# Attention's small per-tile factor operations moved from VectorE to GpSimd, on eight cores

### Which function is being tuned?

```python
q_c = _rms_norm(x @ wq_down.T, q_norm_w)
kv_c = _rms_norm(x @ wkv_down.T, kv_norm_w)
k_nope, v = kv_up[..., :D_NOPE], kv_up[..., D_NOPE:]      # kv_up = kv_c @ wkv_up.T, 16 heads
scores = jnp.einsum('bqhd,bkhd->bhqk', q, k) * scale      # q, k: 128 + 64 (rope) columns
scores = jnp.where(causal[None, None], scores, -jnp.inf)
probs = jax.nn.softmax(scores.astype(jnp.float32), axis=-1)
out = jnp.einsum('bhqk,bkhd->bqhd', probs, v)
x = _layernorm(x + out.reshape(bs, seq_len, NH * D_V) @ wo.T)
x = _layernorm(x + shared_and_routed_mlp(x))
```

### What does the change do?

For tiles of more than one group GpSimd makes the weighted sum (a product, then one or two additions; the accumulating form is gone) and the scaling of fac. VectorE keeps the reciprocal, now two iterations after the tile's end, and waits there for GpSimd's sum (c_tot); GpSimd waits for the reciprocal (c_rcp). Tiles of one group keep VectorE's reciprocal, with a semaphore of their own (c_fac1). GpSimd's queue is reordered for this: each later load of key and value weights is issued behind a head's last tile, and the output weights are loaded behind head 1 and no longer behind head 0.

```diff
--- before.py
+++ after.py
@@ -617,7 +617,7 @@
         top = sbC("top", [128, 16], F32)
         tot = sbC("tot", [128, 16], F32)
         rcp = sbC("rcp", [128, 16], F32)
-        junk = sbC("junk", [128, 4], F32)
+        prod = sbC("prod", [128, 64], F32)
         pS = [ps(f"pSC{i}", [128, 1024], stC) for i in range(2)]
         pB = ps("pBC", [128, 512], stC)
         pT = ps("pTC", [128, 512], stC)
@@ -633,6 +633,10 @@
         c_exp = sem("c_exp")
         c_wgt = sem("c_wgt")
         c_fac = sem("c_fac")
+        c_fac1 = sem("c_fac1")
+        c_tot = sem("c_tot")
+        c_rcp = sem("c_rcp")
+        c_pstep = sem("c_pstep")
         c_step = sem("c_step")
         c_b = sem("c_b")
         c_be = sem("c_be")
@@ -702,14 +706,45 @@
             gps.dma_start(tri[:], trim).then_inc(c_msk, 16)
             for i in range(2):
                 gps.dma_start(qp_sl[i][64:128, :], qpm).then_inc(c_msk, 16)
+            def factors(n):
+
+                G, tile = groups[n][3], groups[n][5]
+                cc = tile_cols(n)
+                o = 4 * (tile % 16)
+                u = tot[:, tile % 16:tile % 16 + 1]
+                step.done(gps.tensor_tensor(prod[:, o:o + G], fac[:, cc], ssum[:, cc],
+                                            ALU.mult))
+                if G == 4:
+                    step.done(gps.tensor_tensor(prod[:, o:o + 2], prod[:, o:o + 2],
+                                                prod[:, o + 2:o + 4], ALU.add))
+                if G == 3:
+                    step.done(gps.tensor_tensor(prod[:, o:o + 1], prod[:, o:o + 1],
+                                                prod[:, o + 2:o + 3], ALU.add))
+                gps.tensor_tensor(u, prod[:, o:o + 1], prod[:, o + 1:o + 2],
+                                  ALU.add).then_inc(c_tot, 1)
+                gps.wait_ge(c_rcp, 6 * groups[n][0] + tile % 8 + 1)
+                gps.tensor_scalar(fac[:, cc], fac[:, cc], rcp[:, tile % 16:tile % 16 + 1],
+                                  0.0, ALU.mult, ALU.add).then_inc(c_fac, 1)
+
             for h in range(1, 4):
-                load_wkg(h)
-            gps.wait_ge(c_pv, NG)
-            for db in range(4):
-                gps.dma_start(W[:, db * 8192:(db + 1) * 8192],
-                              wo_[db]).then_inc(t_wo[db], 16)
-            for h in range(4, NH):
-                load_wkg(h)
+                if h < 3:
+                    load_wkg(h)
+            step = Step(gps, c_pstep)
+            n_wgt = 0
+            for n in range(NGRP):
+                h = groups[n][0]
+                if ends_tile(n) and groups[n][3] > 1:
+                    n_wgt += 1
+                    gps.wait_ge(c_wgt, n_wgt)
+                    factors(n)
+                if n % NG == NG - 1:
+                    if h + 3 < NH:
+                        load_wkg(h + 3)
+                    if h == 1:
+                        gps.wait_ge(c_pv, NG)
+                        for db in range(4):
+                            gps.dma_start(W[:, db * 8192:(db + 1) * 8192],
+                                          wo_[db]).then_inc(t_wo[db], 16)
 
         def c_pe():
             def build(h, k, dst):
@@ -846,7 +881,10 @@
                     h, t, g, G, width, tile = groups[n - 3]
                     c = col(n - 3) - G + 1
                     sca.wait_ge(c_pv, n - 2)
-                    sca.wait_ge(c_fac, tile + 1)
+                    if G > 1:
+                        sca.wait_ge(c_fac, 6 * h + tile % 8 + 1)
+                    else:
+                        sca.wait_ge(c_fac1, 2 * h + tile % 8 - 5)
                     if G > 1:
                         sca.activation(acc[tile % 2][:], pO[tile % 2][:, 0:128], AF.Copy,
                                        scale=fac[:, c:c + 1]).then_inc(c_o1, 1)
@@ -858,7 +896,6 @@
 
         def c_dve():
             step = Step(vec, c_step)
-            n_wgt = 0
             n_o1 = 0
             for n in range(NGRP + 3):
                 if n < NGRP:
@@ -877,22 +914,15 @@
                     vec.wait_ge(c_t, n - 1)
                     vec.tensor_copy(Pt[n % 2][:, 0:width],
                                     pT[:].bitcast(BF16)[:, 0:width]).then_inc(c_te, 1)
-                if ends_tile(n - 1):
-                    h, t, g, G, width, tile = groups[n - 1]
+                if ends_tile(n - 1) and groups[n - 1][3] == 1:
                     cc = tile_cols(n - 1)
+                    vec.wait_ge(c_exp, n)
+                    vec.reciprocal(fac[:, cc], ssum[:, cc]).then_inc(c_fac1, 1)
+                if ends_tile(n - 2) and groups[n - 2][3] > 1:
+                    h, tile = groups[n - 2][0], groups[n - 2][5]
                     u = slice(tile % 16, tile % 16 + 1)
-                    if G > 1:
-                        n_wgt += 1
-                        vec.wait_ge(c_wgt, n_wgt)
-                        step.done(vec.scalar_tensor_tensor(
-                            junk[:, 0:G], fac[:, cc], 1.0, ssum[:, cc], ALU.mult,
-                            ALU.mult, accum_out=tot[:, u]))
-                        step.done(vec.reciprocal(rcp[:, u], tot[:, u]))
-                        vec.tensor_scalar(fac[:, cc], fac[:, cc], rcp[:, u], 0.0, ALU.mult,
-                                          ALU.add).then_inc(c_fac, 1)
-                    else:
-                        vec.wait_ge(c_exp, n)
-                        vec.reciprocal(fac[:, cc], ssum[:, cc]).then_inc(c_fac, 1)
+                    vec.wait_ge(c_tot, 6 * h + tile % 8 + 1)
+                    vec.reciprocal(rcp[:, u], tot[:, u]).then_inc(c_rcp, 1)
                 if ends_tile(n - 3) and groups[n - 3][3] > 1:
                     h, t, g, G, width, tile = groups[n - 3]
                     c = col(n - 3) - G + 1
```

### What does the profiler show before the change?

The page is one execution under the profiler, slowest core; times in us unless marked ns, Lnnn a source line. Parts: engine busy times, 40 slices in busy tenths (PEclk is TensorE's granted clock), DMA queues, the critical chain, the costliest instruction groups (busy, mean ns, idle before and its releaser), DMA issues.

```text
span 2884.7 us, 49150 instructions; the slowest of 8 cores (2877.9 to 2884.7 us)
## 1 busy us (share of the span) xinstructions
PE 2752.2 (95%) x18296; PEld 1490.9 (52%) x18296; DVE 1347.1 (47%) x2557; ACT 803.2 (28%) x1570; POOL 110.5 (4%) x211
## 2 busy tenths in 40 slices
PE   6999989999999999899999999999999999999997
PEld 4754336667666676544444444444444444444442
DVE  4332427778878778845598430212213030211216
ACT  2434006666666666511300000000000000000002
POOL 1100000000000000000000000000000000000000
PEclk9999999999999999999999999999999999999999
DMA  9744343400101000043556444444444444444412
GB/s 156 127 77 81 81 100 60 83 15 11 20 11 20 11 15 12 2 147 61 123 124 117 73 73 77 82 75 73 75 80 80 74 73 77 82 75 73 74 29 117
DMA packets 50083, 203.24 MB, mean 70 GB/s; under 512 B 5888, under 2 KB 18176, under 8 KB 33408
## 3 DMA queue, kind: packets, MB, share of 16 engines
q0 software_dynamic: 34752, 161.53, 32.3%
q1 hardware_dynamic: 15104, 38.57, 4.0%
HBM read 346.90 MB, written 14.68 MB: 125 GB/s over the span
## 4 chain that ended last, share of the span: by engine, by line
PE 83%; DVE 8%; issue 4%; ACT 3%; DMA 1%; DVEq 0%; SPq 0%; POOL 0%; ACTq 0%; POOLq 0%
PE pg L1086 17%; PE pu L1086 17%; PE pd L1104 16%; PE pkvA L329 4%; PE pd L1068 4%; PE pBC L720 3%; PE pSC L749 3%; PE pTC L782 3%; PE pkvA L382 3%; PE pSC L751 3%; PE pOC L795 3%; PE pkvA L422 3%; DVE nmx L868 2%; PE pBC L728 2%; DVE Pt L878 1%
## 5 line engine op out<-in xcount | busy, mean ns | idle before, releaser
L1086 PE MATMUL pg<-x1T,W 128*128 128x512 bf16 x2304 | 520.8, 379 | 1.7 <-ACT x1T L1120 1.7
L1086 PE MATMUL pu<-x1T,W 128*128 128x512 bf16 x2304 | 520.8, 379 | 0.0
L1104 PE MATMUL pd<-W,OH 128*128 128x512 bf16 x2304 | 500.6, 379 | 5.3 <-DVE xs L1230 5.3
L1245 DVE TENSOR_TENSOR OH<-gs,pu 128x512 bf16<-128x512 bf16 x144 | 99.0, 687 | 737.9 <-PE pu L1086 729.9
L1137 ACT ACTIVATE gs<-pg 128x512 bf16<-128x512 f32 x144 | 86.0, 597 | 1261.5 <-PE pg L1086 1261.4
L868 DVE TENSOR_REDUCE nmx<-pSC 128x1 f32<-128x1024 f32 x320 | 355.7, 1112 | 51.6 <-PE pSC L751 31.4
L836 ACT ACTIVATE P<-pSC,nmx 128x1024 bf16<-128x1024 f32 x320 | 328.5, 1027 | 171.1 <-DVE nmx L868 170.9
L1104 PEld LDWEIGHTS pd<-W,OH 128*128 128x128 bf16 x2304 | 223.9, 98 | 280.5 <-issue 13.5
L1086 PEld LDWEIGHTS pg<-x1T,W 128*128 128x128 bf16 x2304 | 225.3, 98 | 273.2 <-issue 1.9
L1086 PEld LDWEIGHTS pu<-x1T,W 128*128 128x128 bf16 x2304 | 225.4, 98 | 271.6
L1227 DVE TENSOR_TENSOR xs<-xs,pd 128x512 f32<-128x512 f32 x256 | 175.6, 688 | 255.6 <-PE pd L1104 255.6
(11 more groups left out here) (172 smaller groups left out, 2078.6 us busy)
## 6 DMA issues: line engine op xcount, KB each, us to landing
W<-wgu POOLq DMA_DIRECT2D x72, 1024.0 KB, 8.2
W<-wdn POOLq DMA_DIRECT2D x36, 1024.0 KB, 8.2
W<-xz POOLq DMA_DIRECT2D x24, 512.0 KB, 8.5
W<-wo POOLq DMA_DIRECT2D x4, 2048.0 KB, 35.2
xs<-xr SPq DMA_DIRECT2D x8, 1024.0 KB, 16.0
stg<-rw SPq DMA_DIRECT2D x16, 512.0 KB, 5.0
out<-xs SPq DMA_DIRECT2D x8, 1024.0 KB, 4.0
W<-wqd POOLq DMA_DIRECT2D x12, 512.0 KB, 5.9
```

What stands on the lines that cost most here:

```text
L1086: mm = ten.matmul(bank[:], gu(gi)[:, o:o + 128], x1T[:, dc * TOK + tt * 512:dc * TOK + tt * 512 + 512], start=(dc == 0), stop=(dc == NDC - 1))
L1104: mm = ten.matmul(pd(n), OH[:, o:o + 128], wd(u)[:, ic * 512:ic * 512 + 512], start=(ic == 0), stop=(ic == 7))
```

### What were the times without the change?

| | |
|---|---|
| time, median of 3 runs | 2888.07 us (2885.55 to 3123.02) |
| the profiled execution | 2885.73 us |
| its span (slowest core; others from 2877.9) | 2884.7 us |
| PE busy | 2752.2 us, 95% |
| VectorE (DVE) busy | 1347.1 us, 47% |
| ScalarE (ACT) busy | 803.2 us, 28% |
| GpSimd (POOL) busy | 110.5 us, 4% |
| granted TensorE clock, by core | 0.990 to 0.994 |

### Faster or slower?

Change in run time: -0.31%.

The changed kernel takes 2878.7 us against 2887.5 us, 8.8 us or 0.3% less: the ratio is 0.9969 with a 95% interval of 0.9956 to 0.9982. The profiled execution took 2878.2 us, its span is 2876.9 us, and the granted clock is 0.992 to 0.995 on all cores.

A forecast was written before the change was run, and what follows sets the result against it. Attention was taken as bounded by TensorE, losing mostly waits for VectorE's copy Pt (56.6 us). About 0.9 us per head over 16 heads made 14 us: 2874 us, 8 in 10 between 2855 and 2892.

The forecast's parts named there:

- VectorE waits for ScalarE after a tile's end anyway: After a tile's end VectorE waits for ScalarE's first scaled output, behind an exponential: 0.80 us before one accumulation.
- the 48 us: VectorE time saved over 96 tiles, about 0.5 us each after the reciprocal; most of it not on the path.
- the small operations of tiles of three and four groups: In these tiles the sum, reciprocal and scaling fall in groups that TensorE paces, so most saved time there is off the path.
- 0.4 us of one wait of TensorE and 0.5 us of another: Two-group tiles: shares of waits of 0.42 and 1.61 us blamed on the small operations; about 0.9 us per head, 14 us.
- the later place: VectorE's reciprocal (164 ns) stays but runs one group later; no separate cost was forecast for the move.
- GpSimd has room: GpSimd's chain: about 4 us from weights to the reciprocal's place, about 2.5 us from there to the scaling's use.
- The strongest way to a slower kernel: GpSimd's operations slow, or slowing VectorE: waits of some 0.5 us in 96 tiles, about 2922 us; slower by over 2%: 0.04.
- the later load of the output weights: Output weights loaded one head later are needed only after attention, so they cost nothing.

### Why was the prediction right, and where its sum was off?

The kernel became 0.3% faster, from 2887.5 to 2878.7 us. The prediction said 2874 us, a gain of 14 us, well within 2%. That most of the moved work would not shorten the kernel was right; where in a head the rest would be won was not, and that the gain came as near to the forecast as it did is in part luck.

**Main cause.** The kernel gained only 8.8 us because most of the moved operations had run in time in which VectorE would have waited. The move takes about 53 us from VectorE in attention: 33.3 us of busy time, and 19.5 us in which it stood between the dependent small operations (9.7 us ahead of the reciprocal, 9.8 ahead of the scaling). Of this 15.0 us came back as a longer wait for ScalarE's first scaled output at a tile's end (70.1 to 85.1 us), 23.7 us as a longer wait for TensorE's scores (33.1 to 56.8 us) and 4.8 us ahead of the copies of Pt (2.5 to 7.3 us). It depended on where an operation stood. Call a step the time from one of VectorE's 20 maxima of a head to the next. In step 19 the small operations of a tile of two groups stood directly ahead of an accumulation that waits for ScalarE: without them the wait grew from 0.37 to 1.06 us, and the step stayed at 3.14 and 3.13 us. The kernels in which VectorE makes the first scaled output itself, and never waits for ScalarE there, show that this wait swallowed gain: there the same move is worth 17.0 us (2866.4 to 2849.4 us) where beside the wait it gave 8.8, and TensorE's wait for transposed groups falls by 13.8 us and not by 3.5. Both of these kernels also have less in ScalarE's queue; what that adds was not measured by itself.

**That VectorE waits for ScalarE after a tile's end anyway, and that most of the 48 us is off the path: right.** The trace after shows the wait grown, from 0.80 us to 1.10 us in the example looked at. ScalarE reaches the scaled output only behind an exponential and, at one point of every head, behind a copy of finished outputs of 1.02 us; the small operations that VectorE has between the maximum and the accumulation are no part of that chain.

**That the small operations of tiles of three and four groups fall in groups that TensorE paces: right for four groups, wrong for the first tile of three.** With the tiles of four groups put back on VectorE the changed kernel took 2877.9 us, no longer than with all on GpSimd, though VectorE was busy 10.9 us more. But behind the first tile of three groups VectorE went straight from the small operations to the next maximum, without a wait for TensorE: that step took 2.40 us before and 1.73 after, and of the 0.67 us 0.37 per head were left two steps later. The prediction put this at nothing, and it is most of the some 0.55 us that a head gained. It is read from the traces of the two kernels; tiles of three groups were not tried alone.

**That 0.4 us of one wait of TensorE and 0.5 us of another would go in each head, where the tiles of two groups begin: this term of the sum was mis-sized.** 0.9 us per head, 14 us in all, was forecast for that stretch; the steps from there to the head's end became 0.09 us per head shorter (13.93 to 13.84 us), and all of attention 8.6 us. I had read the two waits, 0.42 and 1.61 us long, as prolonged by the small operations two groups ahead of them. After the change they measure 0.47 and 1.44 us. Ahead of the first the small operations did hold a maximum up; without them that one comes sooner, but the next one then waits 0.49 us for TensorE's scores, and the transposes behind it wait as long as before. Ahead of the second stands ScalarE: output copy 1.02 us, exponential 1.11 us, scaled output 0.37 us. The recorded waits of TensorE for Pt fell by 3.5 us only; another 4.2 us of the gain stands in the profile as less busy time of TensorE (2752.2 to 2748.0 us), whose ends are modelled, not as a wait that could have been pointed at beforehand.

**A cost that the forecast left out: the later place.** The reciprocal now runs one iteration later, and the prediction priced that at nothing. With all three operations on VectorE at the later place the kernel took 2896.1 us, 9.8 us more than before, and TensorE's wait for Pt rose to 67.8 us: the operations of the tiles of two groups had left the place ahead of the wait for ScalarE, where step 19 is no shorter without them (3.15 and 3.14 us), and steps 18 to 20 grew from 5.65 to 6.98 us per head. With only the reciprocal there, as in the changed kernel, these steps take 5.80 us, 0.15 us more than before: an estimate from this is some 2 us for 16 heads.

**That GpSimd has room, and disturbs nobody: right.** Its product takes 196 ns, its additions 193, its scaling 266 to 270, and VectorE's reciprocal has 0.0 us of idle time ahead of it. With GpSimd's operations left out and VectorE's kept the kernel took 2878.3 us, the same within half a microsecond. The strongest way to a slower kernel, half a microsecond of waiting in each tile, did not come about. The Trainium skill, page "GPSIMD Engine Reference", section "Engine selection", advises VectorE for elementwise work because GpSimd is about twice as slow with two inputs. For these operands of two to four columns the traces give 195 ns on GpSimd beside 151 to 153 ns on VectorE, a factor of 1.3 (VectorE's form also adds up its row, and 83 ns for reading that sum follow it). The spans that the profile gives for GpSimd are rough, but the starts of dependent operations say the same, 0.34 us apart on GpSimd and 0.27 on VectorE. And the advice did not decide: the engine with the slower operation was the one with nothing else to do. The page "SBUF — State Buffer" of the Trainium skill, section "Who interferes with whom", says that VectorE and GpSimd block each other on a shared port in some forms of instruction, but that a reduction of VectorE never does. The trace agrees as far as it goes: the maximum of 1024 columns takes 1219 ns before and 1218 after, the copy of Pt 688 and 686, though few of them can have met an operation of GpSimd, which was busy with these for some 63 of the 680 us read.

**That the later load of the output weights costs nothing: right.** With the loads reordered and nothing else the kernel took 2885.2 us beside 2886.3 us, a ratio of 0.9996 (0.9986 to 1.0006).

### What carries over to other kernels?

Before counting time taken off an engine as a gain, look at what that engine does next: where its next instruction already waits for another engine, the time only makes that wait longer. Here the wait to attack first was the one with ScalarE in it: giving VectorE more work, but no wait for ScalarE (and ScalarE less work), won 19.7 us on the old kernel, twice what the move won, and doubled the worth of the move. So look for each place by itself: the same operations cost nothing ahead of a wait and up to their full length where the next instruction is ready. And a wait of TensorE whose releaser is a copy is to be followed two steps further back, to the instruction that held the copying engine, before it is booked as that engine's fault.

### What did the runs show that I had not expected?

The same three small operations on the same engine, one iteration later, cost 9.8 us: the place of less than a microsecond of work per tile in VectorE's queue counted for as much as taking most of it away. Some of them had stood ahead of a wait for ScalarE and cost nothing there; one iteration later no wait covered them.

Small operations on GpSimd are not much dearer than on VectorE (a product 195 against 151 to 153 ns, a scaling 266 to 270 against 229 to 230 ns), and the hand-over from VectorE's reciprocal, which ended at 820.09 us, to GpSimd's scaling at 820.26 us took 0.17 us.
